# A decoder on one core: the self-attention part reordered, with half of step 0's bias terms made by VectorE and added by DMA

## The edit

Step 0's terms: tile 0 by ScalarE and VectorE, tile 1 by `make_term` and an accumulating DMA. The loops over batches are unrolled. The constants of self-attention move out of `dist[:, 1]` and the first projection and the first group come ahead of the coefficients. The context, the weights and `dist[:, 1]` are loaded during self-attention; the first V, Q and QK products, their copies, the split of the context and the norm for step 0 are put into the last batch. The norm of batch 3 moves into step 0. The core of the diff:

```diff
@@ SyncE: loads
-            for dst, name in ((ident[:], "ident"), (wqkvT, "wqkvT"), (woT, "woT"), ...
+            for dst, name in ((wqkvT, "wqkvT"), (ident[:], "ident"), (cos, "cos"), (sin, "sin"), ...
+                if name == "wqkvT":
+                    sp.dma_start(sa_xT, d["xT"][0]).then_inc(xT_ld, 16)
...
-            sp.wait_ge(x_written, B)
-            sp.dma_start(kept, ...).then_inc(x_kept, 16)          # now in pair G == 1
...
             load_ctxT(0)
+            sp.wait_ge(nmask_done, 1)
+            sp.dma_start(maskb[:], d["mask"][1].to_broadcast([P, T])).then_inc(mask_ld, 16)
+            sp.wait_ge(dist_ld, 16)
+            sp.dma_start(dist[:, 1], f_tiles[1]).then_inc(dist_ld, 16)
+            for b in range(1, B):
+                sp.wait_ge(sa_qkv, FT * b)
+                sp.dma_start(sa_xT, d["xT"][b]).then_inc(xT_ld, 16)
+            sp.wait_ge(sa_rope, B)
             load_ffn(0)
@@ GpSimd
+            def sa_terms():
+                for n in range(HID):
+                    b, i = divmod(n, 2 * SG)
+                    if b == B - 1 and i == 2:
+                        root(B - 1, FT)
+                    pool.wait_ge(made, n + 1)
+                    add(n, 0, relu[:, n % 2, BY_DMA])
+                    if b < B - 1 and i == 2 * SG - 1:
+                        root(b, FT)
@@ TensorE, sa_batch
+                    else:
+                        pe.wait_ge(sa_scored, 2 * GH * SG * B)
+                        bank6(("XN1", 0), 0)
+                        bank7(("V0", 0), 1)
+                        bank7(("V1", 0), 2)
                     sa_outputs(b, g)
                 if more:
                     sa_turn(b + 1)
                     sa_head_scores(b + 1, 0)
+                else:
+                    bank6(("Q", 0), 3)
...
                 last.then_inc(sa_oT, 1)
+                if not more:
+                    bank7(("QK", 0), 0)
@@ ScalarE, sa_batch
+                    elif not more:
+                        value_copy("V0", 0, 1)
+                        value_copy("V1", 0, 2)
...
-                        bias_relu(2 * (group + 1), 0, dist[:, 0])
+                        bias_relu(2 * (group + 1), 0, dist[:, 0], slice(0, 1))
@@ VectorE
+            def sa_term(n):
+                if n >= 2:
+                    for i in range(2):
+                        dve.wait_ge(added[i], 16 * (n - 1))
+                make_term(n, n % 2, dist[:, 0])
...
+                    else:
+                        copy6(("XN1", 0), 0)
+                    if g == 1 and not more:
+                        norm_stats(lambda t: xs[:, 0, t, :], FT, 0.0)
-                    bias_term(2 * group, 0, False)
+                    bias_term(2 * group, 0, False, [0])
+                    sa_term(2 * group)
...
                     if g < SG - 1:
-                        bias_term(2 * group + 1, 1, False)
+                        bias_term(2 * group + 1, 1, False, [0])
+                        sa_term(2 * group + 1)
+                    elif not more:
+                        split_low(0, 0)
+                        negate_mask(1)
...
+                if not more:
+                    copy_qk(0, 0)
-                bias_term(2 * (b + 1) * SG - 1, 1, False)
+                bias_term(2 * (b + 1) * SG - 1, 1, False, [0])
+                sa_term(2 * (b + 1) * SG - 1)
...
-            sa_rotate(FIRST_BATCH)                                # after the coefficients
+            dve.wait_ge(const_ld, 16 * 7)
+            sa_rotate(FIRST_BATCH)
+            sa_first_group(FIRST_BATCH)
+            coefficients()
```

More of the change, by code:

```diff
@@ L88 @@
 CHAINED = HID + 1
+CHAINED_FIRST = HID
 LINE_PAIR = 3
@@ L93 @@
 NORMS = 2
-CHAIN_SA = 3 + 4
 def every_pair(emit):
@@ L133, in build @@
         nbto = sb("nbto", [P, STEPS])
+        nbto_dma = sb("nbto_dma", [P, 1])
         xs = sb("xs", [P, B, FT, D])
@@ L206, in build @@
         kept = nc.dram_tensor("kept", (P, TOK), F32).ap()
[L207 to L213, removed]
+        cos = wf1[:, :].rearrange("p (a b) -> p a b", a=FT)
+        sin = wf2[:, :, :].rearrange("p f d -> p (f d)").rearrange("p (a b) -> p a b", a=FT)
+        flatH = hT[:, :, :].rearrange("p a b -> p (a b)")
+        wqkvT, cmask, sa_xT = flatH[:, 0:3 * D], flatH[:, 3 * D:6 * D], flatH[:, 6 * D:8 * D]
+        woT = outT[:, 0, :]
         hmask = sb("hmask", [P, SH])
@@ L230, in build @@
         ri_sa = sb("ri_sa", [P, 2, GH])
-        flatQ = prob[:, :, :].rearrange("p i t -> p (i t)")
-        w_in, b_in, c_in = (flatQ[:, i * TERMS:(i + 1) * TERMS] for i in range(3))
-        w_neg, w_abs, w_tmp = (flatV[:, i * TERMS:(i + 1) * TERMS] for i in range(3))
+        x_sa = hT[:, :, :].rearrange("p a b -> p (a b)")
+        flatD1 = dist[:, 1].rearrange("p a b -> p (a b)")
+        w_in, b_in, c_in, w_neg, w_abs, w_tmp = (flatD1[:, i * TERMS:(i + 1) * TERMS] for i in range(6))
         by_step = lambda x: x.rearrange("p (s j) -> p s j", j=HID)
-        x_sa = hT[:, :, :].rearrange("p a b -> p (a b)")
         flatR = relu[:, :, :, :].rearrange("p a b c -> p (a b c)")
@@ L287, in _ @@
             sp.sem_inc(sa_added, 1)
-            for dst, name in ((ident[:], "ident"), (wqkvT, "wqkvT"), (woT, "woT"), (hmask[:], "hmask"),
-                              (cmask, "cmask"), (cos, "cos"), (sin, "sin")):
+            for dst, name in ((wqkvT, "wqkvT"), (ident[:], "ident"), (cos, "cos"), (sin, "sin"), (hmask[:], "hmask"),
+                              (cmask, "cmask"), (woT, "woT")):
                 sp.dma_start(dst, d[name]).then_inc(const_ld, 16)
+                if name == "wqkvT":
+                    sp.dma_start(sa_xT, d["xT"][0]).then_inc(xT_ld, 16)
             for dst, name in ((w_in, "wth"), (b_in, "bth"), (c_in, "wto"), (nbto[:], "bto")):
                 sp.dma_start(dst, d[name].to_broadcast(dst.shape)).then_inc(coef_ld, 16)
+            sp.dma_start(dist[:, 0], f_tiles[0]).then_inc(dist_ld, 16)
+            sp.dma_start(maskb[:], d["mask"][0].to_broadcast([P, T])).then_inc(mask_ld, 16)
             sp.dma_start(xs[:], x_tiles).then_inc(x_ld, 16)
[L294 to L303, removed]
-            sp.wait_ge(x_written, B)
-            sp.dma_start(kept, xs[:].rearrange("p b t d -> p (b t d)")).then_inc(x_kept, 16)
-            sp.wait_ge(dist_ld, 16)
-            sp.dma_start(dist[:, 1], f_tiles[1]).then_inc(dist_ld, 16)
             def load_wo(half, row):
@@ L339, in pair @@
                 elif p == 4 and s < STEPS - 2:
-                    sp.wait_ge(made, HID * s + 1)
+                    sp.wait_ge(made, HID * (s + 1) + 1)
                     sp.wait_ge(relu_done, HID * (s + 1))
@@ L353, in pair @@
                     load_ffn(s)
+                if G == 1:
+                    sp.wait_ge(x_written, B)
+                    sp.dma_start(kept, xs[:].rearrange("p b t d -> p (b t d)")).then_inc(x_kept, 16)
                 if 1 <= G < GROUPS - 1:
@@ L399, in root, with add @@
                                         ).then_inc(std_ready, 1)
-            def add(s, n, buf):
+            def add(n, parity, buf):
                 for i, (lo, hi) in enumerate(HALVES):
-                    if s * CHAINED + n > 0:
-                        pool.wait_ge(added[i], 16 * (s * CHAINED + n))
-                    nc.gpsimd.dma_start(sums[:, (s + 1) % 2, BY_DMA, lo:hi], buf[:, lo:hi], accum_op=ALU.add
+                    if n > 0:
+                        pool.wait_ge(added[i], 16 * n)
+                    nc.gpsimd.dma_start(sums[:, parity, BY_DMA, lo:hi], buf[:, lo:hi], accum_op=ALU.add
                                         ).then_inc(added[i], 16)
+            def sa_terms():
[7 more added lines that the diff above has]
+                        root(b, FT)
             def pair(s, p, G):
-                if p == 1 and s >= 1:
+                if p == 1:
                     root(B + NORMS * s, FT)
@@ L420, in pair @@
                         pool.wait_ge(nmask_done, s + 2)
[L421 to L428, removed]
+                        add(CHAINED_FIRST + s * CHAINED, (s + 1) % 2, maskb)
+                    pool.wait_ge(made, (s + 1) * HID + u + 1)
+                    add(CHAINED_FIRST + s * CHAINED + u + 1, (s + 1) % 2, relu[:, u % 2, BY_DMA])
+            sa_terms()
             every_pair(pair)
@@ L515, in sa_batch, with bank6 @@
                 last.then_inc(sa_y, 1)
[L517 to L522, removed]
             def weights_there(G):
                 pe.wait_ge(w_ld[G % 2], 16 * (G // 2 + 1))
-            def bank6(task):
+            def bank6(task, bank=6):
                 name, at = task
-                ps = psum[:, 6, :]
+                ps = psum[:, bank, :]
                 if SIX[task] > 0:
@@ L560, in bank6, with bank7 @@
                 last.then_inc(six, 1)
-            def bank7(task):
+            def bank7(task, bank=7):
                 name, at = task
-                ps = psum[:, 7, :]
+                ps = psum[:, bank, :]
                 if SEVEN[task] > 0:
@@ L656, in pair @@
```

(139 more changed lines are left out.)

10 lines of the change are left out of this document (4 added, 6 removed).

## The program it belongs to

```python
# x (4, 256, 128), ctx (4, 1601, 128), dist (4, 256, 1601), mask (4, 1, 1, 1601)
x = layernorm(x + self_attention(x, Wqkv, Wo))          # 16 heads of 8, causal, rotary
x = layernorm(x + cross_attention_stack(x))             # 4 layers x 4 batches = 16 steps
x = layernorm(x + moe_ffn(x))                           # 8 experts, top 128 tokens each

def cross_attention_stack(x):                           # T = 1601, 16 heads of 64, K = 32
    for i in range(4):
        xn = norm(x)
        q, k, v = xn @ Wq[i] * 64**-0.5, ctx @ Wk[i], ctx @ Wv[i]
        bias = relu(dist[..., None] @ Wth[i] + bth[i]) @ Wto[i] + bto[i]      # 32 terms
        x = x + softmax(k q + mask + bias) @ v @ Wo[i]
        x = x + relu(norm(x) @ Wf1[i] + bf1[i]) @ Wf2[i] + bf2[i]
    return norm(x)
```

## The kernel as it stood

| what | value |
|---|---|
| time, median of 3 | 3889.22 us (3885.89 to 3891.17) |
| the profiled execution's own time | 3892.16 us |
| its span | 3890.4 us |
| mean granted clock of TensorE | 0.967 |
| TensorE matmul busy | 3687.3 us (95%) |
| VectorE busy | 3287.1 us (84%) |
| ScalarE busy | 2974.6 us (76%) |
| GpSimd busy | 909.6 us (23%) |

### One profiled run, no edit

The page is one execution under the profiler, slowest core; times in us unless marked ns, Lnnn a source line. Parts: engine busy times, 40 slices in busy tenths (PEclk is TensorE's granted clock), DMA queues, the critical chain, the costliest instruction groups (busy, mean ns, idle before and its releaser), DMA issues. The chain is left out here.

```text
span 3890.4 us, 81250 instructions
## 1 busy us (share of the span) xinstructions
PE 3687.3 (95%) x32204; PEld 3382.8 (87%) x32204; DVE 3287.1 (84%) x5418; ACT 2974.6 (76%) x4723; POOL 909.6 (23%) x1036
## 2 busy tenths in 40 slices
PE   4777999999999999999999999999999999999977
PEld 3666999999999999999999989999999999999954
DVE  6776998988898988988888989889888889886447
ACT  4675888888788888888887888888888878886631
POOL 0001222222222222322222232223222322220000
PEclk8668999999999999999999999999999999999979
DMA  1005787777787787877777877878777878772000
GB/s 63 2 0 134 154 160 153 151 155 150 145 165 151 155 163 149 158 154 147 157 151 145 170 147 152 162 149 158 153 150 156 157 145 162 144 134 57 10 26 20
DMA packets 199966, 506.94 MB, mean 130 GB/s; under 512 B 24368, under 2 KB 61744, under 8 KB 199600
## 3 DMA queue, kind: packets, MB, share of 16 engines
q0 software_dynamic: 142560, 405.82, 57.9%
q1 hardware_dynamic: 57040, 96.04, 7.7%
HBM read 94.96 MB, written 1.05 MB: 25 GB/s over the span
## 5 line engine op out<-in xcount | busy, mean ns | idle before, releaser
L795 ACT ACTIVATE probT<-banks 128x512 f32<-128x512 f32 (+1 forms) x2048 | 937.3, 513 | 551.5 <-PE banks L440 548.2
L406 POOL DMA_DIRECT2D sums<-relu x960 | 839.0, 932 | 2219.6 <-DVE relu L918 1596.1
L591 PE MATMUL banks<-ctxT,qk_sb 128*128 128x400 f32 (+1 forms) x6144 | 1250.0, 352 | 2.6 <-issue 1.6
L591 PEld LDWEIGHTS banks<-ctxT,qk_sb 128*128 128x128 f32 x6144 | 1091.3, 189 | 5.8 <-issue 2.4
L913 DVE SCALAR_TENSOR_TENSOR sums<-relu,slope,sums 128x1601 f32<-128x1601 f32 x529 | 992.9, 1882 | 44.8 <-ACT relu L741 42.6
L440 PE MATMUL banks<-ident,prob 128*128 128x128 f32 (+1 forms) x6848 | 946.1, 277 | 49.1 <-ACT sums L763 41.8
L440 PEld LDWEIGHTS banks<-ident,prob 128*128 128x128 f32 (+1 forms) x6848 | 786.4, 142 | 184.8 <-issue 90.8
L741 ACT ACTIVATE relu<-dist,neg_knot 128x1601 f32<-128x1601 f32 (+1 forms) x512 | 880.5, 1720 | 43.3 <-DVE sums L913 41.9
L784 ACT ACTIVATE prob<-prob,nm 128x1601 f32<-128x1601 f32 x512 | 838.2, 1637 | 82.5 <-DVE nm L1104 76.8
L1104 DVE CUSTOM_DVE_ANT_0 prob<-banks,sums 128x1200 f32<-128x1200 f32 x512 | 719.3, 1405 | 204.8 <-PE banks L591 114.8
L626 PE MATMUL banks<-probT,value 128*64 128x128 f32 (+1 forms) x13312 | 784.4, 275 | 23.8 <-DVE xcur L1063 23.8
(11 more groups left out here) (148 smaller groups left out, 2171.1 us busy)
## 6 DMA issues: line engine op xcount, KB each, us to landing
sums<-relu POOLq DMA_DIRECT2D x480, 400.5 KB, 5.7
sums<-relu POOLq DMA_DIRECT2D x480, 400.0 KB, 4.2
dist<-in_fside SPq DMA_DIRECT2D x16, 1601.0 KB, 8.5
wpair<-in_wpair SPq DMA_DIRECT2D x128, 192.0 KB, 3.7
maskb<-in_mask SPq DMA_DIRECT2D x16, 800.5 KB, 7.5
ctxT_in<-in_ctxT SPq DMA_DIRECT2D x16, 800.5 KB, 5.8
wo<-in_wo SPq DMA_DIRECT2D x256, 32.0 KB, 3.3
sums<-maskb POOLq DMA_DIRECT2D x15, 400.5 KB, 4.4
```

The lines of the kernel that those rows point to most:

```text
L406: nc.gpsimd.dma_start(sums[:, (s + 1) % 2, BY_DMA, lo:hi], buf[:, lo:hi], accum_op=ALU.add).then_inc(added[i], 16)
L591: last = mat(psum[:, 3 * c + i, 0:z - a], qk_sb[:, parity, qp, k % 2, (k // 2) * P:(k // 2 + 1) * P].bitcast(F32R), ctxT[:, s % 2, cp, a:z ...
L795: last = fun(probT[0:m, (u - 1) % 2, ts[0]:ts[-1] + 1, :], psum[0:m, 4 + g % 2, 0:len(ts) * P].rearrange("p (t q) -> p t q", q=P), ACT.Copy)
```

## Timing with the edit

The kernel now needs 1.1% less time.

| what | before | changed kernel |
|---|---|---|
| time, median | 3890.19 us (3885.89 to 3894.20, 4 runs) | 3849.82 us (3845.82 to 3850.25, 4 runs) |
| ratio to before | | 0.9894, 95% interval 0.9877 to 0.9911 |
| the profiled execution's own time | 3892.16 us | 3845.82 us |
| its span | 3890.4 us | 3844.0 us |
| mean granted clock | 0.967 | 0.971 |

The account below looks back on a forecast made before the run. The prediction took no engine alone to bound the self-attention stage: TensorE, VectorE and ScalarE wait in turn. Front, hand-over and stage summed as 3889 - 8 - 20 - 11 = 3850 us, 8 times in 10 between 3830 and 3870.

Parts of the forecast that it names:

- Front: Before the first projection: VectorE's 7.85 us of idle time goes, as coefficients fill in behind the first group; 8 us saved.
- Hand-over: Last self-attention batch to first cross-attention scores: about 26 of 28.5 us go, moved work returns about 6; net 20 us.
- Stage: Self-attention: VectorE saves 0.77 us per term, 25 us over 32 terms; less than half counted, 11 us.
- The chain of adds keeps up: Self-attention's accumulating DMAs: landing takes 5.7 us per half, two terms fall in some 15 us, so adds should keep up.
- The way to the other side: Self-attention stage: granted clock stays at 0.5, TensorE's 191 us become 256, 65 us more, time 3915 us; slower 0.04.

## Looking back

### Why the prediction held in its sum, and where its reasons missed

The change made the kernel 40 us faster, 3890.2 to 3849.8 us, and 3850 was forecast. Main cause: the reordering around self-attention brings 30 us (with step 0's bias terms put back as before and all else changed, the kernel takes 3861.2 us). By the traces, 10 of these are at the front and 20 at the hand-over to cross-attention. Making one tile of these terms by VectorE and DMA brings the other 11. That the sum came out to within 1 us is partly luck: the front gave 2 us more than forecast, the two figures of the hand-over were each off by 2 us and cancelled, and the reason for the 11 us did not hold.

**Front, 8 us forecast.** Right. VectorE's idle time ahead of the first projection was to vanish. The projection starts at 10.9 instead of 34.9 us, the coefficients come behind the first group of heads, and the next group starts at 40.9 instead of 51.3 us: 10.4 us. Up to that point VectorE was busy for 26.3 us before and 26.4 us after, so all of it is idle time.

**Hand-over, 26 us forecast less 6 us of moved work.** Right in its net. The first cross-attention scores follow the reciprocal of the last self-attention group by 5.6 instead of 29.8 us, which is 24.2 us and not 26; the last group grew by 4.0 us and not 6. In the kernel with the terms put back the first twelve units took 0.6 us more: 24.2 - 4.0 - 0.6 = 19.6 us, against 20. With loads, first norm and products moved back behind the last batch the kernel took 10.1 us more; that edit left batch 3's own norm where the change had put it, and the other half of the gain is read from traces alone.

**Stage, 11 us forecast because VectorE saves 0.77 us per term and under half of that counts.** The stage runs from the first mask of the second group of heads to the last reciprocal of self-attention. The size held, 11.3 us in the medians between the kernel with the terms put back and the changed kernel; the reason did not, so the match is luck. The step that failed is that VectorE's saved 0.77 us per term makes the gain. With an extra addition of 0.77 us for VectorE behind each term and an extra relu of 1.24 us for ScalarE ahead of each relu, the two engines had back most of the work that the change had taken from them (188.9 and 166.1 us busy in the stage, against 192.9 and 172.9 with the terms put back), and the time was still 3849.2 us, against 3850.8 for the changed kernel run beside it.

What the runs show in its place is that the order of the work counts, and only in part how. When, on top of the extra work, VectorE's product and the extra addition were put ahead of the add that releases ScalarE, the time was 3856.9 us, 7.7 us more with the same instructions. An explanation that fits: with the terms put back, VectorE adds both tiles, 3.8 us, before ScalarE may make the next relu, of 2.96 us. The second relu of a group then ends when the masks of the next group are already there, and the exponentials wait. In the changed kernel the release comes after 1.9 us and the relu takes 1.63 us. For the last group of heads of each of the four batches, added up, the exponentials followed the masks by 8.3 us with the terms put back and by 8.4 with the late release, but by 1.3 us in the changed kernel and 2.7 with the extra work alone. TensorE, which waits for ScalarE's copies, stood still in the stage for 62.1 us with the terms put back, 59.4 with the late release, 50.6 and 54.3 in the changed kernel and 56.5 with the extra work alone.

That the earlier release made the 11 us is not shown by this. In the changed kernel without extra work, the same exchange of product and add made the time 3840.0 us, 10 us less and not more, and no trace shows where these 10 us came from. The last 4 us between 3856.9 and 3861.2 are not settled either.

**The chain of adds keeps up, so that the accumulating DMAs delay nobody.** Right in the stage, where VectorE waited for them for 0.2 us. Missed behind it: the second unit of step 0 follows 8.0 us after the first instead of 6.0, after a product that waited for an add for 1.9 us. This is the row of that product in the changed kernel:

```profile
289.97 1.11 DVE L923 TENSOR_SCALAR relu<-dist,knot,slope 128x1601 f32<-128x1601 f32 x1 [1.88 <-DMA sums<-relu]
```

With the product put ahead of tile 0's add in each term, its accumulating DMA is issued earlier and that wait is gone.

**The way to the other side, the clock at 0.5 through the stage.** It did not come: the granted clock of the stage was 0.65 to 0.69, against 0.66 before, so TensorE was at 1.2 GHz for part of it and at 2.4 GHz for the rest (0.50 in the last group of both traces of the changed kernel). But the clock is where the runs differ: the changed kernel spread from 3845.8 to 3856.9 us, and in its two traces the same TensorE work took 179.0 us at 0.69 and 190.7 us at 0.65. The Trainium skill, "TensorE: Matmul & The Clock Gate", section "Part 1: The HAM clock gate", says that the gate has these two levels and that the number of matmuls which one kernel runs at the lower one, counted at its start, differs from run to run. The two traces agree in the middle of a kernel: the same stage had a granted clock of 0.69 in one and 0.65 in the other.

For the two prices per term, the Trainium skill, "VectorE: DVE Perf Modes", section "The perf-mode tier table", gives `tensor_scalar` on fp32 in SBUF twice the rate of `tensor_tensor`. The trace points the same way, with a factor of 1.7 for whole instructions of 1601 columns: 1.11 us for the product, a `tensor_scalar`, and 1.88 us for the add, which also reads two tensors.

### What to carry to other kernels

Give work back to test a gain: if the time doesn't return, the busy time was not the cause. In a loop of engines that wait for each other, look at the order in each block and at which operation releases the next engine, and measure both orders: here a late release cost 7.7 us beside extra work, and the same exchange gained 10 us without it. Where a stage runs with TensorE partly at its lower clock, one trace can be 8 us off for one and the same kernel, so compare medians, and compare TensorE's idle time beside its busy time.

### What the runs showed of the hardware that was not expected

The spread of one kernel lies in self-attention alone: from the 12th unit of step 0 to the end all traces of these kernels took 3489.0 to 3492.5 us, while the stage of one kernel took 233.3 and 241.3 us. Short groups show it best. In the first trace of the changed kernel the third group, from the second reciprocal to the third, took 10.42 us at a granted clock of 0.83:

```profile
65.27:75.69 10.42, 8.23 (x50) 7.30 (x49) 8.63 (x23) 9.32 (x23) 3.91 (x5) 0.83 0.94 172
```

In the second it took 13.72 us at 0.62:

```profile
66.98:80.70 13.72, 12.10 (x53) 10.77 (x54) 8.68 (x23) 8.71 (x22) 4.33 (x4) 0.62 0.73 133
```

TensorE was busy for all but 2.2 and 1.6 us of these, so the difference is in TensorE's busy time, which is longer at the lower granted clock. And exchanging two neighbouring calls per term moved the median by 10 us, more than any time of an operation that it moves.
